# Order of the first loads, and when expert weights are cast, in a local-attention and mixture-of-experts block

**Profile.** How to read it: one execution, slowest core, us unless ns; L and a number is a source line. 1 busy time by engine, 2 the same in 40 slices (tenths; PEclk the granted TensorE clock), 3 DMA queues, 4 the chain that set the end, 5 groups by cost and what they waited for, 6 DMA issues and landing times.

```text
span 1548.5 us, 19049 instructions; the slowest of 8 cores (1506.0 to 1548.5 us)
## 1 busy us (share of the span) xinstructions
PE 1185.7 (77%) x6405; PEld 552.2 (36%) x6405; DVE 643.8 (42%) x1252; ACT 519.7 (34%) x568; POOL 263.0 (17%) x286
## 2 busy tenths in 40 slices
PE   0577888697643279889999999997999899998000
PEld 0232333232211134334445555553554455554000
DVE  4148588687866252621112222221222122221688
ACT  1147978778843143111111112111111111111112
POOL 3000000000000001000013333332333233320430
PEclk9799999898865689999999999998999999999555
DMA  9999999999999977996482473499369611956894
GB/s 248 138 106 108 111 111 104 138 108 143 125 151 145 176 128 160 165 151 96 96 187 64 150 280 88 107 308 245 81 112 307 231 47 55 343 195 249 296 324 161
DMA packets 87789, 253.13 MB, mean 163 GB/s; under 512 B 25103, under 2 KB 25487, under 8 KB 82576
## 3 DMA queue, kind: packets, MB, share of 16 engines
q0 software_dynamic: 65712, 176.72, 63.5%
q1 hardware_dynamic: 19680, 71.00, 12.8%
q10 hardware_dynamic: 2304, 4.20, 0.8%
HBM read 554.30 MB, written 110.36 MB: 429 GB/s over the span
## 4 chain that ended last, share of the span: by engine, by line
PE 60%; DVE 10%; DMA 9%; ACT 7%; issue 5%; DVEq 4%; another core or an unknown queue 3%; POOL 0%; ACTq 0%; POOLq 0%; SPq 0%
PE po L746 12%; PE pg L716 11%; PE pu L722 11%; DMA wbuf<-wb,idxw 5%; ACT arg L821 4%; PE pg L665 4%; PE psc L516 4%; PE po L684 4%; PE pu L672 4%; PE pq L489 3%; PE pq L500 2%; DMA wrtb<-wrt 2%; DVE arg L982 2%; DMA ysh_d<-yo 1%
## 5 line engine op out<-in xcount | busy, mean ns | idle before, releaser
L821 ACT ACTIVATE arg<-arg 128x2048 bf16<-128x2048 bf16 x128 | 237.5, 1900 | 46.1 <-DVE arg L982 45.9
L879 ACT ACTIVATE sg<-pg 128x512 bf16<-128x512 f32 x161 | 92.0, 572 | 432.6 <-PE pg L716 289.9
L395 POOL DMA_INDIRECT wbuf<-wb,idxw x148 | 146.9, 993 | 413.1 <-PE pu L722 225.0
L716 PE MATMUL pg<-wbuf,xT 128*128 128x512 bf16 (+1 forms) x936 | 206.1, 363 | 6.3 <-DMA wbuf<-wb,idxw 5.0
L746 PE MATMUL po<-wbuf,hT 128*128 128x512 bf16 x858 | 199.1, 389 | 14.9 <-DMA wbuf<-wb,idxw 14.9
L516 PE MATMUL psc<-arg,vspb 128*16 128x512 bf16 x512 | 147.5, 419 | 75.4 <-ACT arg L821 74.9
L722 PE MATMUL pu<-wbuf,xT 128*128 128x512 bf16 (+1 forms) x936 | 204.5, 361 | 0.0
L1398 DVE TENSOR_TENSOR hb<-sg,pu 128x512 bf16<-128x512 bf16 (+1 forms) x117 | 75.3, 643 | 295.6 <-PE pu L722 295.6
L982 DVE TENSOR_TENSOR arg<-pjw,qw 128x2048 bf16<-128x2048 bf16 x128 | 154.6, 1223 | 47.1 <-PE psc L516 43.6
L886 ACT ACTIVATE yo<-po 128x512 f32<-128x512 f32 x110 | 65.4, 597 | 300.5 <-PE po L746 227.8
L746 PEld LDWEIGHTS po<-wbuf,hT 128*128 128x128 bf16 x858 | 85.5, 100 | 122.5 <-issue 26.4
(11 more groups left out here) (186 smaller groups left out, 1052.5 us busy)
## 6 DMA issues: line engine op xcount, KB each, us to landing
wb<-wp POOLq DMA_DIRECT2D x12, 2048.0 KB, 169.4
eo_d<-yo SPq DMA_DIRECT2D x39, 512.0 KB, 2.9
wb<-wp POOLq DMA_DIRECT2D x6, 2816.0 KB, 186.2
wbuf<-wp POOLq DMA_DIRECT2D x6, 2048.0 KB, 23.8
wb<-wp POOLq DMA_DIRECT2D x6, 1536.0 KB, 158.6
wbuf<-wp POOLq DMA_DIRECT2D x3, 2816.0 KB, 56.8
x<-x SPq DMA_DIRECT2D x4, 2048.0 KB, 22.7
x_d<-x SPq DMA_DIRECT2D x16, 512.0 KB, 16.3
```

Of the source, the lines that this page charges most:

```text
L395: e.indirect_dma_start(out=wbuf[b][:, PBASE[q]:PBASE[q] + PIECE[q]], out_offset=None, in_=d_wb[q][0:n * 128, :], in_offset=bass.IndirectOf ...
L716: r = e.matmul(pg[n % 2][:, 0:w], xT[j % 2][:, k * 128:(k + 1) * 128], wbuf[buf_of(j)][:, o:o + w], start=(k == 0), stop=(k == HC - 1))
L821: e.activation(arg[n % NARG][:], arg[n % NARG][:], AF.Tanh).then_inc(S["s_tanh"], 1)
```

**Old kernel.**

| what | before |
|---|---|
| time, median of 3 (lowest to highest) | 1563.05 us (1556.93 to 1569.62) |
| the profiled execution: its time, and its span (slowest core, 3) | 1549.99 us, 1548.5 us |
| spans of the eight cores | 1506.0 to 1548.5 us |
| busy: PE, DVE, ACT | 1185.7, 643.8, 519.7 us |
| chain that ended last: PE, DVE, DMA, ACT, issue | 60%, 10%, 9%, 7%, 5% |
| GpSimd's queue (q0): bytes, share of 16 engines' span | 176.72 MB, 63.5% |
| one cast of 2048 KB, median from issue to landing | 169.4 us |
| one straight cast of 2048 KB into `wbuf`, the same | 23.8 us |
| first and second projection weight, issue to landing | 44.8, 58.5 us |

**Computes.**

```python
# layer 0, per batch element: x [2048, 1024] float32
h = layernorm(x)
proj, q = pad(h) @ w2, h @ w1                       # 1024 x 1024 each
score = tanh(proj[window of 16] + q[:, None]) @ v   # 16 scores per token
att = einsum(softmax(score), pad(h)[window of 16])
x = x + layernorm(att)
# layer 1
h = layernorm(x)
s = softmax(h @ w_router.T)                         # 8 experts, the best 2, weights normalised
y = sum over the two: w_e * ((silu(h @ wg_e) * (h @ wu_e)) @ wd_e)      # 1024 -> 1408 -> 1024
y = y + (silu(h @ wg_s) * (h @ wu_s)) @ wd_s        # shared expert
x = x + layernorm(y)
```

**Change tried.** The projection weights are loaded in two column halves ahead of most constants, and the tokens in five groups of which the last two wait for the first halves. Two small constants come in a layout with contiguous rows. The warming matmuls are 12 instead of 24 and need no loaded operand. Four sets (rows 0 to 3) are cast during the attention; row 4 follows after the first expert's straight cast, row 5 in sixteen parts in blocks 0 to 15 and row 6 in sixteen parts in blocks 14 to 29. Loads for blocks 2 to 7 read float32 rows; for blocks 8 to 17 two loads are issued to each piece, one of cast rows 0 to 3 and one of float32 rows 4 and 5, with indices out of bounds in the one that doesn't apply; later ones read cast rows. Other semaphore counts follow.

```diff
-NCAST = 6
-K_LAST = 16
+NCAST, NEARLY = 6, 4
+I_TWO, I_ALL, I_LAST = 4, 9, 16
...
+XG = [(0, 1), (1, 3), (3, 5), (5, 9), (9, 16)]
+NX0, NX1 = 5, 9
 WINS = [5, 9, 13, 16]
-NCONST = 6
+NCONST = 5
 NQ = KW * (HC // GW)
...
         def sync_program(e):
-            for q in range(4):
-                e.dma_start(out=x2[:, q * 4 * H:(q + 1) * 4 * H],
-                            in_=x_tp[:, q * 4:(q + 1) * 4, :]).then_inc(S[f"ld_x{q}"], 16)
-            e.dma_start(out=idf[:], in_=d_id).then_inc(S["ld_idf"], 16)
-            e.dma_start(out=cst[:], in_=d_cst).then_inc(S["ld_cst"], 16)
+            for n, (lo, hi) in enumerate(XG):
+                if n == 3:
+                    e.dma_start(out=idf[:], in_=d_id).then_inc(S["ld_idf"], 16)
+                    e.dma_start(out=cst[:], in_=d_cst).then_inc(S["ld_cst"], 16)
+                    e.wait_ge(S["ld_w0"], 32)
+                e.dma_start(out=x2[:, lo * H:hi * H], in_=x_tp[:, lo:hi, :]).then_inc(S[f"ld_x{n}"], 16)
...
         def gpsimd_program(e):
-            e.dma_start(out=idb[:], in_=d_id).then_inc(S["ld_const"], 16)
+            e.dma_start(out=idb[:], in_=d_id).then_inc(S["ld_idb"], 16)
+            def load_w(half):
+                cols = slice(half * 512, half * 512 + 512)
+                for dst, src in ((w1s, d_w1), (w2s, d_w2)):
+                    e.dma_start(out=dst.rearrange("p (c j) -> p c j", j=H)[:, :, cols],
+                                in_=src.rearrange("(c p) j -> p c j", p=128)[:, :, cols]).then_inc(
+                        S[f"ld_w{half}"], 16)
+            load_w(0)
+            e.dma_start(out=vsp[:], in_=d_vsp).then_inc(S["ld_const"], 16)
+            load_w(1)
             e.dma_start(out=onesb[:], in_=d_ones).then_inc(S["ld_const"], 16)
             e.dma_start(out=trib[:], in_=d_tri).then_inc(S["ld_const"], 16)
-            e.dma_start(out=vsp[:], in_=d_vsp.rearrange("(c p) j -> p c j", p=128)).then_inc(
-                S["ld_const"], 16)
             e.dma_start(out=band[:], in_=d_band).then_inc(S["ld_const"], 16)
-            e.dma_start(out=wrt[:], in_=d_wrt.rearrange("(c p) j -> p c j", p=128)).then_inc(
-                S["ld_const"], 16)
-            e.dma_start(out=w1s[:], in_=d_w1.rearrange("(c p) j -> p c j", p=128)).then_inc(
-                S["ld_w"], 16)
-            e.dma_start(out=w2s[:], in_=d_w2.rearrange("(c p) j -> p c j", p=128)).then_inc(
-                S["ld_w"], 16)
+            e.dma_start(out=wrt[:], in_=d_wrt).then_inc(S["ld_const"], 16)
...
+            def cast_part(row, k):
+                q, r0 = k // 4, row * 128 + k % 4 * 32
                 e.dma_start(out=d_wb[q][r0:r0 + 32, :].rearrange("p (c j) -> (p c) j", j=1024),
                             in_=d_wp[q][r0:r0 + 32, :].rearrange("p (c j) -> (p c) j", j=1024),
-                            max_dma_last_dim=4096).then_inc(S["cv_6"], 16)
+                            max_dma_last_dim=4096).then_inc(S[f"cv_{row}"], 16)
...
-            def load(s, q):
-                b, i = buf_of(s), s // 2
-                n = 2 * i if i <= 3 else NCAST if i < K_LAST else NCAST + 1
-                if q == 0 and s % 2 == 0 and i <= 3:
-                    for row in range(n - 2, min(n, NCAST - 1)):
-                        e.wait_ge(S[f"cv_{row}"], 16 * NP)
-                if s in (6, 7):
-                    e.wait_ge(S[f"cv_{NCAST - 1}_{q}"], 16)
-                if s == 2 * K_LAST and q == 0:
-                    e.wait_ge(S["cv_6"], 16 * 4 * NP)
+            def load_from(src, n, idx, s, q):
+                b = buf_of(s)
                 e.indirect_dma_start(
                     out=wbuf[b][:, PBASE[q]:PBASE[q] + PIECE[q]], out_offset=None,
-                    in_=d_wb[q][0:n * 128, :],
+                    in_=src[q][0:n * 128, :],
                     in_offset=bass.IndirectOffsetOnAxis(
-                        ap=idxw[:, block_of(s):block_of(s) + 1], axis=0),
+                        ap=idx[:, block_of(s):block_of(s) + 1], axis=0),
                     bounds_check=bc_w[n], oob_is_err=False).then_inc(S[f"lw{q}_{b}"], 16)
+            def load(s, q):
+                i = s // 2
+                if i < I_TWO:
+                    load_from(d_wp, NCAST, idxw, s, q)
+                elif i < I_ALL:
+                    if s == 2 * I_TWO and q == 0:
+                        for row in range(NEARLY):
+                            e.wait_ge(S[f"cv_{row}"], 16 * NP)
+                    load_from(d_wb, NEARLY, idxw, s, q)
+                elif i < I_LAST:
+                    if s == 2 * I_ALL and q == 0:
+                        e.wait_ge(S["cv_4"], 16 * NP)
+                        e.wait_ge(S["cv_5"], 16 * 4 * NP)
+                    load_from(d_wb, NCAST, idxw, s, q)
+                else:
+                    if s == 2 * I_LAST and q == 0:
+                        e.wait_ge(S["cv_6"], 16 * 4 * NP)
+                    load_from(d_wb, NCAST + 1, idxw, s, q)
+            def load_rest(s, q):
+                i = s // 2
+                if I_TWO <= i < I_ALL:
+                    e.wait_ge(S[f"lw{q}_{buf_of(s)}"], 16 * (i + (s % 2) + i - I_TWO))
+                    load_from(d_wp, NCAST, idxl, s, q)
+            for row in range(NEARLY):
+                for q in range(NP):
+                    cast(row, q)
             e.wait_ge(S["t_q"], NSP * HC)
             e.wait_ge(S["t_p"], NSP * HC)
             e.wait_ge(S["t_band"], 10)
             for q in (0, 2):
                 cast_in(1, R_SHARED, q, f"ld_s{q}")
-            for q in (1, 2, 3):
-                cast(NCAST - 2, q)
             attention_over(e)
...
             for q in (1, 3):
                 cast_in(1, R_SHARED, q, f"ld_s{q}")
-            cast(NCAST - 1, 0)
             e.wait_ge(S["s_xm"], TT)
             e.wait_ge(S["st_x2"], 16 * TT)
             for q in range(NP):
                 cast_in(0, R_FIRST, q, f"ld_e{q}")
-            for q in range(1, NP):
-                cast(NCAST - 1, q)
+            for q in range(NP):
+                cast(4, q)
...
-                if 8 <= s < 8 + 4 * NP:
-                    cast_last(s - 8)
-                for q in (0, 1, 3, 2):
-                    if q == 3:
-                        if s and next_of(s - 1) is not None:
-                            e.wait_ge(S["t_o"], 2 * (M0 + s))
-                            load(next_of(s - 1), 3)
-                    elif nxt is not None:
-                        e.wait_ge(S["t_u"], N0 + 3 * s + q + 1)
-                        load(nxt, q)
+                if s < 4 * NP:
+                    cast_part(5, s)
+                if 14 <= s < 14 + 4 * NP:
+                    cast_part(6, s - 14)
+                prv = next_of(s - 1) if s else None
+                if prv is not None:
+                    load_rest(prv, 2)
+                if nxt is not None:
+                    e.wait_ge(S["t_u"], N0 + 3 * s + 1)
+                    load(nxt, 0)
+                    e.wait_ge(S["t_u"], N0 + 3 * s + 2)
+                    load_rest(nxt, 0)
+                    load(nxt, 1)
+                if prv is not None:
+                    e.wait_ge(S["t_o"], 2 * (M0 + s))
+                    load(prv, 3)
+                if nxt is not None:
+                    e.wait_ge(S["t_u"], N0 + 3 * s + 3)
+                    load_rest(nxt, 1)
+                    load(nxt, 2)
+                if prv is not None:
+                    load_rest(prv, 3)
...
-                    e.matmul(psc[:, 0:512], idb[:], arg[0][:, 0:512], start=True, stop=True)
+                    e.matmul(psc[:, 0:512], arg[0][:, 0:128], arg[0][:, 0:512], start=True, stop=True)
...
+            e.wait_ge(S["v_warm"], 1)
+            e.wait_ge(S["v_var"], 1)
+            warm_burst(12)
+            e.wait_ge(S["ld_idb"], 16)
+            for beta in range(5):
+                win(beta)
+            for c in range(HC):
+                if c % 4 == 0:
+                    e.wait_ge(S[f"ld_w{c // 4}"], 32)
+                query(0, c)
+                project(0, c)
             e.wait_ge(S["ld_idf"], 16)
             e.wait_ge(S["ld_const"], 16 * NCONST)
-            e.wait_ge(S["v_warm"], 1)
-            warm_burst(24)
-            for beta in range(5):
-                win(beta)
-            e.wait_ge(S["ld_w"], 32)
-            for c in range(HC):
-                query(0, c)
...
-            e.wait_ge(S["ld_const"], 16 * NCONST)
-            e.wait_ge(S["ld_cst"], 16)
             for beta in range(5):
                 win(beta)
             for c in range(HC):
+                if c < 4:
+                    stats1(NX0 + c)
+                if c == 4:
+                    variance("1", NX0, NX1)
                 project(0, c)
+                if c == 4:
+                    affine("1", NX0, NX1, 2)
+            e.wait_ge(S["ld_const"], 16 * NCONST)
+            e.wait_ge(S["ld_cst"], 16)
...
+                e.tensor_scalar(tb[:, 0:NJ], ij, float(NEARLY), BIG, op0=A.is_lt, op1=A.mult)
+                e.drain()
```

(87 more changed lines are left out.)

**After the run.** The edit cost 2.8% of the run time.

| what | before | changed |
|---|---|---|
| median of 4 (lowest to highest), us | 1559.99 (1541.49 to 1569.62) | 1577.96 (1571.11 to 1579.63) |
| ratio to before, 95% interval | 1 | 1.0282 (1.0216 to 1.0349) |
| profiled execution, span of core 3, us | 1548.5 | 1578.0 |
| first query, us | 65.3 | 32.0 |
| first score, us | 103.0 | 80.3 |

The changed kernel is slower, by 2.8% by the ratio; the two medians lie 1.2% apart and the two profiled spans 1.9%. Up to the first block it is 41.9 us ahead; then the block stage loses 71.1 us; the tail is alike (118.6 and 118.9 us). -41.9 + 71.1 + 0.3 = 29.5 us, the difference of the two spans. Core 3 is typical: in the mean of the eight cores the first block begins 39.0 us earlier and the block stage takes 67.4 us longer (615.3 and 682.7 us).

What follows compares the result with a forecast made beforehand. The prediction took the kernel as serial by stages, three of them touched: 1563 - 22 (start) - 32 (shared expert) + 10 (experts' blocks) = 1519 us, range 1493 to 1548.

Steps and rivals of the forecast that it cites:

- The block stage, 10 us lost: Experts' blocks: one more set cast there, casts overlapping expert changes, GpSimd waiting for pieces in steps 6 to 17; 10 us lost.
- The start, 22 us: Start: first weight halves ahead of other constants, first query near 38 us; 22 of 27 us counted as gain.
- the shared expert, 32 us: Shared expert: TensorE's 35.2 us wait for a shared weight piece mostly goes, as three casts leave the queue; 32 us gained.
- The other side: Expert changes: serialised loads and second casts starve TensorE some 20 us at each of three; about 1592 us; slower 0.05.

**Why the prediction was wrong.**

Forecast were 1519 us, a gain of 44; measured were 1577.96 us against 1559.99, and a ratio of 1.0282 (1.0216 to 1.0349). The main cause is in the block stage: for blocks 8 to 17 GpSimd issues two loads to each piece and waits for the first to land before it issues the second. That wait and the second load together cost 55 us: with both left out and every cast where the change put it, the kernel took 1522.58 us (ratio to before 0.9802, 0.9701 to 0.9903).

- **The block stage, 10 us lost: this is the step that failed.** The prediction named the right mechanism, GpSimd waiting for one piece before it asks for the next, but sized it from TensorE's idle time before, almost none, instead of adding up GpSimd's own step. (It placed these waits in steps 6 to 17; the code has them in steps 6 to 16.) The stage grew by 71.1 us (628.0 to 699.1 on core 3). A first sum was to be had from the trace of before: a request to load takes 1.0 us and 0.3 us more to the next, its landing comes after 4.5 us in the median, a block of TensorE takes 15.3 us. Nine indirect requests and a part of a cast are some 12 us; two or more landings waited out bring it beyond 15.3. In the changed kernel the five ordinary steps, in which no load moves weights, took 14.9 to 19.6 us, and the five at changes of expert 27 to 46 us, as each wait there is the length of a real transfer. Ten steps that had taken 153.1 us took 255.2. Of these 102 us 89 lie in the five steps at changes of expert and 13 in the ordinary ones.
- **Wait or request?** Neither alone carries the loss of 56.3 us on core 3 (699.1 us against 642.8 with neither; 56.0 in the mean of the eight cores). With the second loads left out and the wait kept, the kernel took 1547.72 us, and 19.6 us of the loss were there on core 3, 28.6 in the mean. With all second loads kept but each issued a step later, when the first had mostly landed, it was 18.8 us and 22.4. The wait sets the length of the steps at changes of expert (155.9 us for the five with the wait alone, 165.9 with both). The doubled requests keep GpSimd from catching up between them: the five ordinary steps took 65.5 us with the wait alone and 89.3 with both, against 76.6 us of TensorE. The requests without a wait that bites fit in an ordinary step (15.3 us each). What they cost at the changes of expert, where that kernel still stood for landings, is open: dropping their wait outright would leave two transfers to one buffer unordered, and was not tried. By the Trainium skill's page "DMA: Bandwidth & Descriptors", section "Two DMAs through the same engine are not ordered", a later transfer on the same queue may not be relied on to come after an earlier one, and the issuing engine has to wait for the semaphore; no run here tests that rule, but the traces show what obeying it costs.
- **Casts in the block stage.** They were priced together with the waits at 10 us. With the moved casts and single loads the stage takes 642.8 us against 628.0 on core 3, and 626.7 against 615.3 in the mean, so what the change does to this stage apart from the second loads, the moved casts above all, costs some 11 to 15 us, more than the whole term. Moving them was still right: with the same set of weights (row 5) cast whole ahead of the blocks, TensorE stood 33.7 us for the first gather behind it and the kernel took 1566.56 us. Casting the set's parts two to a block instead of one did not help (1534.2 us).
- **The start, 22 us, and the shared expert, 32 us.** The first query came at 32.0 us (forecast 38), TensorE then stood 7.6 us for VectorE at the first eviction, as forecast, and the first score came 22.7 us earlier. Of the 54 us for both stages 41.9 were there at the first block. The wait of 35.2 us for a shared piece went, but the shared stage shortened only by 22.4 us (304.3 to 281.9), partly because TensorE now waits 10.2 us, before 3.8, for ScalarE to evict outputs, and the chain of waits has the store of those rows ahead of it. The 35.2 us were also the longest such wait of the eight cores; the mean was 23.4. That the two gains are separate terms was wrong. With the new start and the old order of casts the kernel took 1575.66 us (ratio 1.0109), slower than before, because the shared weights, though requested 19 us earlier, did not land earlier: TensorE waited for them 43.7 to 69.1 us on the eight cores, before 6.6 to 35.2 us. So the start, 20 us at the end of the attention, is worth nothing with the casts as they were. Why the weights landed 15 us later than before in the mean, and not merely as late, is open. What the new order of casts is worth with the old start was not tried.
- **The other side.** The way to slower that the prediction named, serialised loads starving TensorE at the changes of expert, is the one that came; it was given a chance of 5%. It put some 20 us at each of three changes and nothing on the steps between. In the trace the loads with a wait meet two changes, the second one far dearer than the first (64 us and 25 us over GpSimd's usual steps), and the steps between add 13 us.

**What to carry to other kernels.**

Where one engine issues all loads, add up its own step, requests and every wait for a landing, and hold the sum against the consumer's step; that the consumer was never idle before says nothing about the slack of the issuer. A load whose index makes it skip everything still costs its request and, if something waits for it, its landing. Before counting an earlier start as gained, look at what else on a shared queue must have finished by then: here TensorE came 20 us sooner to the end of a backlog of casts and only waited longer.

**What the runs showed of the hardware.**

- An indirect load that moves nothing kept GpSimd busy for 1.0 us (0.3 us more between two). The loads into the weight buffers of the kernel before in 801 to 1166 us, most of which move nothing, landed 4.5 us after their issue in the median and 2.1 us at least. The Trainium skill's page "DMA: Bandwidth & Descriptors", section "Anatomy of one DMA — SWDGE (gpsimd) path", gives a fixed cost of about 2.0 us for a transfer; the lowest landing agrees. That the median is longer because of what stands ahead in the same queue is likely, not shown.
- In 1000 to 1100 us of the changed kernel TensorE was busy for 61.3 us, with pauses of up to 13.4 us, and the granted clock was 0.84. The eight matmuls after a pause of 5.75 us at 904 us took 3.19 us instead of 1.89.
- The profile's "HBM read" rose by 224.9 MB through loads that moved nothing, at the same bytes on the queue.
